# Norms of k from the diagonal of K K^T, entered into the decay product as a per-row scalar

### What does this kernel compute?

```python
q, k, v = silu(causal_conv4(x @ W_qkv))           # per head of 128
q = q * rsqrt(sum(q*q) + 1e-6); k = k * rsqrt(sum(k*k) + 1e-6)
for t in range(256):
    state = state * exp(g_t)
    delta = beta_t * (v_t - k_t @ state)
    state = state + outer(k_t, delta)
    o_t = q_t @ state
out = (rms_norm(o) * (1 + norm_w) * silu(z)) @ W_out.T
```

### What was edited?

The squares and the ones-products of k are dropped, on ScalarE and TensorE. Sums of squares of k are taken by VectorE from the diagonal blocks of K K^T in PSUM, times the identity, with the sum along the row as a second result (`k_squares`, before each `decayed`), and turned into reciprocals. The decays no longer hold the norm in their exponent; the product of decays and K K^T, two `tensor_tensor` instructions for both value heads, becomes four `scalar_tensor_tensor`, one for each head and block column, with the reciprocal as scalar. `bias_j` goes. The norm of k that scales v is taken a slot later, in `k_norms`.

```diff
                 def kq_sums(it, z_before):
-                    wait(pe, kq_sq, it, 2)
+                    wait(pe, kq_cv, it, 2)
+                    wait(pe, kq_sq, it, 1)
...
-                    for ct, sq in ((0, junk[:, :]), (1, cbuf[:, 0, :, :].rearrange("p b t -> p (b t)"))):
-                        for i in range(4):
-                            ins = mm(bank[0][:, 4 * ct + i:4 * ct + i + 1], sq[:, i * P:(i + 1) * P], onesc[:, :],
-                                     start=True, stop=True)
+                    for i in range(4):
+                        ins = mm(bank[0][:, i:i + 1], junk[:, i * P:(i + 1) * P], onesc[:, :], start=True, stop=True)
...
                 def step1(it, bi):
-                    wait(pe, a_ab, it, 2 * bi)
+                    wait(pe, a_ab, it, bi)
...
-                def norms(it):
+                def q_norms(it):
...
+                    a(lns[:, 0, s4], bank[0][:, 0:4], ACT.Ln, bias=epsb[:, 1:2]).then_inc(b_ln.sem, 1)
+                    wait(act, b_ln, it, 1)
+                    a(rq[:, s4], lns[:, 0, s4], ACT.Exp, scale=-0.5).then_inc(b_rq.sem, 1)
+
+                def k_norms(it):
...
+                    wait(act, k_dg, it, 4)
+                    a(lns[:, 1, s4], ssk[:, s4], ACT.Ln).then_inc(b_lk.sem, 1)
+                    wait(act, b_lk, it, 1)
                     wait(act, r_1, it.at(-4), 2)
                     a(nk[:, s4], lns[:, 1, s4], ACT.Exp, scale=0.5).then_inc(b_nk.sem, 1)
-                    a(rq[:, s4], lns[:, 0, s4], ACT.Exp, scale=-0.5).then_inc(b_rq.sem, 1)
...
                 def decays(it, bi):
-                    wait(act, b_bias, it, 1)
...
-                        a(E[:, bi, v, 0:S], GB[:, it.s % 2, 2 * bi + v, :], ACT.Exp, bias=biasJ[:, v, t:t + 1])\
+                        a(E[:, bi, v, 0:S], GB[:, it.s % 2, 2 * bi + v, :], ACT.Exp, bias=TG[:, t, h:h + 1])\
...
-                def square_kq(it, ct):
+                def square_q(it):
...
                 def slot(it):
-                    norms(i2)
+                    q_norms(i2)
+                    k_norms(i1)
...
-                    square_kq(i3, 0)
+                    square_q(i3)
...
-                    square_kq(i3, 1)
...
-                def bias_j(it):
...
+                def k_squares(it, bi):
+                    t = 2 * batch(it, bi)
...
+                    wait(dve, a_pe, it, bi + 1)
+                    for c, kk in ((0, bank[2][:, S:S + P]), (1, bank[3][:, P:2 * P])):
+                        v_.scalar_tensor_tensor(out=dgj[:, c, :], in0=kk, scalar=EPS, in1=ident[:, :], op0=ALU.add,
+                                                op1=ALU.mult, accum_out=ssk[:, t + c:t + c + 1]).then_inc(k_dg.sem, 1)
+                    wait(dve, k_dg, it, 2 * bi + 2)
+                    v_.reciprocal(kin[:, t:t + 2], ssk[:, t:t + 2]).then_inc(k_inv.sem, 1)
 
                 def decayed(it, bi):
+                    k_squares(it, bi)
...
-                    for lo, w, ps in ((0, S, bank[2][:, :]), (S, P, bank[3][:, 0:S])):
-                        e = E[:, bi, :, lo:lo + w].unsqueeze(2).to_broadcast([P, 2, 2, w])
-                        kk = ps.rearrange("p (a i) -> p a i", a=2).unsqueeze(1).to_broadcast([P, 2, 2, w])
-                        o = AB[:, 2 * b:2 * b + 2, 2 * lo:2 * lo + 2 * w].rearrange("p v (a i) -> p v a i", a=2)
-                        v_.tensor_tensor(o, e, kk, ALU.mult).then_inc(a_ab.sem, 1)
+                    wait(dve, k_inv, it, bi + 1)
+                    for c, lo, w, ps in ((0, 0, S, bank[2][:, :]), (1, S, P, bank[3][:, 0:S])):
+                        for v in range(2):
+                            e = E[:, bi, v, lo:lo + w].unsqueeze(1).to_broadcast([P, 2, w])
+                            o = AB[:, 2 * b + v, 2 * lo:2 * lo + 2 * w].rearrange("p (a i) -> p a i", a=2)
+                            ins = v_.scalar_tensor_tensor(out=o, in0=ps.rearrange("p (a i) -> p a i", a=2),
+                                                          scalar=kin[:, 2 * b + c:2 * b + c + 1], in1=e,
+                                                          op0=ALU.mult, op1=ALU.mult)
+                    ins.then_inc(a_ab.sem, 1)
...
                 def slot(it):
-                    bias_j(i2)
```

More of the change, by code:

```diff
@@ L155, in block_kernel @@
         rq = sb("rq", [P, NT])
-        biasJ = sb("biasJ", [P, 2, NT])
+        ssk = sb("ssk", [P, NT])
+        kin = sb("kin", [P, NT])
+        dgj = sb("dgj", [P, 2, P])
         ssO = sb("ssO", [P, NT])
@@ L210, in block_kernel @@
         kq_si = Signal(sem("kq_si"), 2)
-        kq_sq = Signal(sem("kq_sq"), 2)
+        kq_sq = Signal(sem("kq_sq"), 1)
         kq_ss = Signal(sem("kq_ss"), 1)
@@ L223, in block_kernel @@
         b_rq = Signal(sem("b_rq"), 1)
-        b_bias = Signal(sem("b_bias"), 1)
+        b_lk = Signal(sem("b_lk"), 1)
+        k_dg = Signal(sem("k_dg"), 4)
+        k_inv = Signal(sem("k_inv"), 2)
         g_mask = Signal(sem("g_mask"), 2)
@@ L227, in block_kernel @@
         a_pe = Signal(sem("a_pe"), 2)
-        a_ab = Signal(sem("a_ab"), 4)
+        a_ab = Signal(sem("a_ab"), 2)
         l_st = Signal(sem("l_st"), 16 * NQ)
@@ L343, in blocks_out @@
                     seen()
-                    wait(sp, a_ab, it, 4)
+                    wait(sp, a_ab, it, 2)
                     seen()
@@ L517, in phase0 @@
                     wait(pe, y_dg, it, 3)
-                    wait(pe, a_ab, it, 4)
+                    wait(pe, a_ab, it, 2)
                     wait(pe, y_3, it, bi)
@@ L721, in norms @@
                     s4 = slice(4 * it.s, 4 * it.s + 4)
-                    wait(act, b_bias, it.at(-4), 1)
+                    wait(act, c_ev, it.at(-4), 4)
                     wait(act, kq_ss, it, 1)
-                    a(lns[:, :, s4], bank[0][:, 0:8].rearrange("p (a t) -> p a t", a=2), ACT.Ln, bias=epsb[:, 1:2])\
-                        .then_inc(b_ln.sem, 1)
+                    a(lns[:, 0, s4], bank[0][:, 0:4], ACT.Ln, bias=epsb[:, 1:2]).then_inc(b_ln.sem, 1)
                     wait(act, b_ln, it, 1)
+                    a(rq[:, s4], lns[:, 0, s4], ACT.Exp, scale=-0.5).then_inc(b_rq.sem, 1)
+                def k_norms(it):
+                    if not it.live:
+                        return
+                    s4 = slice(4 * it.s, 4 * it.s + 4)
+                    wait(act, b_nk, it.at(-4), 1)
+                    wait(act, k_dg, it, 4)
+                    a(lns[:, 1, s4], ssk[:, s4], ACT.Ln).then_inc(b_lk.sem, 1)
+                    wait(act, b_lk, it, 1)
                     wait(act, r_1, it.at(-4), 2)
                     a(nk[:, s4], lns[:, 1, s4], ACT.Exp, scale=0.5).then_inc(b_nk.sem, 1)
-                    a(rq[:, s4], lns[:, 0, s4], ACT.Exp, scale=-0.5).then_inc(b_rq.sem, 1)
                 def decays(it, bi):
@@ L733, in decays @@
                         return
-                    wait(act, b_bias, it, 1)
+                    if (it.n, it.s) == (0, 0):
+                        act.wait_ge(s_tg, 1)
                     wait(act, g_mask, it, 2)
-                    wait(act, a_ab, it.at(-1), 2 * bi + 2)
+                    wait(act, a_ab, it.at(-1), bi + 1)
                     t = 4 * it.s + 2 * bi
                     for v in range(2):
-                        a(E[:, bi, v, 0:S], GB[:, it.s % 2, 2 * bi + v, :], ACT.Exp, bias=biasJ[:, v, t:t + 1])\
+                        h = 2 * it.n + v
+                        a(E[:, bi, v, 0:S], GB[:, it.s % 2, 2 * bi + v, :], ACT.Exp, bias=TG[:, t, h:h + 1])\
                             .then_inc(e_ex.sem, 1)
-                        a(E[:, bi, v, S:3 * P], GM[:, 2 * bi + v, :], ACT.Exp, bias=biasJ[:, v, t + 1:t + 2])\
+                        a(E[:, bi, v, S:3 * P], GM[:, 2 * bi + v, :], ACT.Exp, bias=TG[:, t + 1, h:h + 1])\
                             .then_inc(e_ex.sem, 1)
@@ L768, in tap_kq @@
                         wait(act, t_kq, it.n, 1)
-                        wait(act, kq_ss, it, 0)
+                        wait(act, kq_si, it.at(-1), 2)
                     else:
@@ L782, in silu_kq @@
                     a(KQ[:, b:b + 2, ct, :], cbuf[:, 0, :, :], ACT.Silu).then_inc(kq_si.sem, 1)
-                def square_kq(it, ct):
+                def square_q(it):
                     if not it.live:
                         return
-                    wait(act, kq_si, it, ct + 1)
+                    wait(act, kq_si, it, 1)
                     wait(act, kq_ss, it, 0)
                     b = 2 * (it.s % 2)
-                    o = junk[:, :].rearrange("p (b t) -> p b t", b=2) if ct == 0 else cbuf[:, 0, :, :]
-                    a(o, KQ[:, b:b + 2, ct, :], ACT.Square).then_inc(kq_sq.sem, 1)
+                    a(junk[:, :].rearrange("p (b t) -> p b t", b=2), KQ[:, b:b + 2, 0, :], ACT.Square)\
+                        .then_inc(kq_sq.sem, 1)
                 def tap_v(it, vt):
@@ L993, in weights_o @@
                                          ALU.mult).then_inc(wo_sc.sem, 1)
-                def bias_j(it):
+                def k_squares(it, bi):
```

(13 more changed lines are left out.)

### What did one profiled run look like?

The page is one execution under the profiler, slowest core; times in us unless marked ns, Lnnn a source line. Parts: engine busy times, 40 slices in busy tenths (PEclk is TensorE's granted clock), DMA queues, the critical chain, the costliest instruction groups (busy, mean ns, idle before and its releaser), DMA issues. The chain is left out here.

```text
span 2463.7 us, 43348 instructions
## 1 busy us (share of the span) xinstructions
PE 2218.4 (90%) x13764; PEld 1703.3 (69%) x13764; DVE 1407.1 (57%) x2557; ACT 1380.8 (56%) x3307; POOL 1301.4 (53%) x4298
## 2 busy tenths in 40 slices
PE   2579999999999999999999999999999999968863
PEld 1257777777777777777777777777777777755552
DVE  5346666666666666666666666666666666553101
ACT  3446666666666666666666666666666666531110
POOL 1166556666655656566666565666556665602002
PEclk8679999999999999999999999999999999987986
DMA  1222222222222222221222222222222222130123
GB/s 40 86 58 51 54 52 52 55 52 52 55 55 57 56 48 57 56 55 48 56 51 59 52 61 49 52 56 57 54 52 54 52 53 50 35 110 34 39 79 107
DMA packets 267378, 138.86 MB, mean 56 GB/s; under 512 B 214832, under 2 KB 233232, under 8 KB 267024
## 3 DMA queue, kind: packets, MB, share of 16 engines
q1 hardware_dynamic: 239760, 64.79, 11.9%
q10 hardware_dynamic: 25856, 67.11, 9.8%
q0 software_dynamic: 1536, 4.20, 0.5%
HBM read 110.62 MB, written 25.43 MB: 55 GB/s over the span
## 5 line engine op out<-in xcount | busy, mean ns | idle before, releaser
L1225 POOL TENSOR_TENSOR tmpL<-AL,XL 128x60 f32<-128x60 f32 (+24 forms) x1984 | 561.5, 283 | 624.3 <-DMA AL<-a_blocks 473.9
L1229 POOL TENSOR_TENSOR XL<-XL,tmpL 128x60 f32<-128x60 f32 (+24 forms) x1984 | 577.3, 291 | 155.4
L1024 DVE SCALAR_TENSOR_TENSOR cbuf<-bank,ckq,cbuf 128x510 f32<-128x510 f32 (+2 forms) x384 | 286.7, 747 | 98.4 <-ACT cbuf L773 89.0
L1024 DVE SCALAR_TENSOR_TENSOR cbuf<-bank,cv,cbuf 128x510 f32<-128x510 f32 (+2 forms) x384 | 286.3, 745 | 17.0 <-ACT cbuf L800 6.0
L1108 DVE STREAM_TRANSPOSE X<-Y 32x256 f32<-32x256 f32 x192 | 83.3, 434 | 314.8 <-DMA Y<-x_blocks 310.8
L614 PE MATMUL bank<-wo,zs 128*128 128x256 f32 x1024 | 245.7, 383 | 1.1 <-DVE zs L1081 0.9
L1019 DVE TENSOR_TENSOR AB<-E,bank 128x1024 f32<-128x1024 f32 (+1 forms) x256 | 231.8, 947 | 6.0 <-PE bank L511 3.7
L773 ACT ACTIVATE cbuf<-bank,ckq 128x512 f32<-128x512 f32 x128 | 87.9, 687 | 258.0 <-PE bank L415 246.0
L521 PE MATMUL bank<-X,AB 128*128 128x64 f32 x1024 | 163.9, 313 | 59.5 <-DVE X L1108 58.8
L415 PE MATMUL bank<-xnT,wkq 128*128 128x512 f16 x768 | 191.9, 387 | 15.7 <-DVE cbuf L1024 13.7
L614 PEld LDWEIGHTS bank<-wo,zs 128*128 128x128 f32 x1024 | 184.8, 190 | 21.3 <-issue 1.4
(11 more groups left out here) (183 smaller groups left out, 4449.3 us busy)
## 6 DMA issues: line engine op xcount, KB each, us to landing
GB<-g_rows ACTq DMA_DIRECT2D x64, 512.0 KB, 4.8
AL<-a_blocks ACTq DMA_DIRECT2D x64, 512.0 KB
a_blocks<-AB SPq DMA_DIRECT2D x256, 32.0 KB, 1.7
x_blocks<-XL SPq DMA_DIRECT2D x64, 128.0 KB, 4.3
Y<-x_blocks SPq DMA_DIRECT2D x256, 32.0 KB, 2.3
AB<-in_W SPq DMA_DIRECT2D x12, 352.0 KB, 3.9
wst<-in_Wkq SPq DMA_DIRECT2D x16, 256.0 KB, 3.6
wst<-in_Wv SPq DMA_DIRECT2D x16, 256.0 KB, 2.5
```

What stands on the lines that cost most here:

```text
L1024: ins = v_.scalar_tensor_tensor(out=c, in0=ps[:, :, 0:S - d], scalar=taps[:, 3 - d:4 - d], in1=c, op0=ALU.mult, op1=ALU.add)
L1225: g_.tensor_tensor(t, a_blk[:, j, j + 1:BLK].unsqueeze(1).to_broadcast([P, k, m]), XL[:, r, 0:k, j].unsqueeze(2).to_broadcast([P, k, m]), ...
L1229: ins = g_.tensor_tensor(o, o, t, ALU.subtract)
```

### How fast was the old version?

| | before |
|---|---|
| time, median of 3 (lowest to highest) | 2473.86 us (2470.72 to 2474.07) |
| profiled execution: time / span | 2465.47 us / 2463.7 us |
| TensorE matmul busy | 2218.4 us (90%) |
| VectorE busy | 1407.1 us (57%) |
| ScalarE busy | 1380.8 us (56%) |
| GpSimd busy | 1301.4 us (53%) |
| 300 to 2000 us: TensorE busy | 1659.60 of 1700 us |

### What was predicted before the run?

TensorE was taken to bound the slots, with a path from AB to X beside it with hardly any slack. About 1.1 us more a slot, 64 x 1.1 = 70 us, gave 2545 us, range 2465 to 2605.

### Faster or slower?

The kernel now needs 1.4% more time.

| | before | after |
|---|---|---|
| time, median of 4 (lowest to highest) | 2473.97 us (2470.72 to 2476.11) | 2509.13 us (2492.47 to 2517.27) |
| ratio after / before, 95% interval | | 1.0135 [1.0074, 1.0195] |
| profiled execution: time / span | 2465.47 / 2463.7 us | 2516.6 / 2514.9 us |
| TensorE matmul busy | 2218.4 us (90%) | 2170.2 us (86%) |
| VectorE busy | 1407.1 us (57%) | 1516.6 us (60%) |

Slower by 35 us. The two profiled executions lie 51 us apart, more than the medians, so what is read from the traces is somewhat larger than the 35 us. TensorE has less to do and the kernel takes longer, so the time must be in waiting. First, what the changed work costs: groups by shape of the kernel after, 300 to 2000 us, the rows that answer to the earlier trace rows.

The account below looks back on a forecast made before the run.

Parts of the forecast that it names:

- VectorE's delay: VectorE's work ahead of AB: each of two batches 1.6 us longer, AB ready about 2.7 us later in every slot.
- TensorE's saving: One half of the ones-products taken off TensorE: 1.03 us a slot, 66 us over 64 slots.
- Hardly any slack: Path beside TensorE from AB through DRAM, AL load and Y to X: X there half a microsecond before the next slot.
- The busy time of the split product: VectorE's two products of 1.21 + 0.68 us, as four, should cost 0.6 us more.
- sums and reciprocal: VectorE's two diagonal sums and the reciprocal, estimated to add about 1.0 us.
- The idle time ahead of the taps: VectorE's idle 0.51 us before the taps, said to absorb part of the first batch's delay.
- Most of the freed 1.03 us is eaten by direct stalls: On TensorE: later second K K^T product and late taps of v for its transposes eat most of the freed 1.03 us.
- The second K K^T product: On TensorE: said to be held up by VectorE's later first batch; no size of its own.
- Y sometimes overtakes the AL load: Inverses' return: a later AL load sometimes lets Y return ahead, clearing that wait; about 1.1 us more a slot, not 2.7.

### Why the prediction had the direction right and the size wrong

The forecast was 2545 us, 71 us slower; measured were 2509.13 us, 35 us slower.

**The main cause.** The change puts 1.23 us more work on VectorE in each of two batches per slot, ahead of AB, the product of decays and K K^T. The diagonal blocks of AB go out to DRAM, come back with the AL load, are inverted and return as X, on which the next slot of TensorE starts. Averaged over the slots, the AL load goes out 19.59 us after the start of a slot instead of 18.25, 1.34 us later, and X is ready 13.5 us behind it with the change as without. TensorE now waits for X at the end of nearly every slot, 48 times between 300 and 2000 us instead of 27 and for 92.0 us instead of 40.4, so the slot became as long as this path: 33.12 us instead of 32.27. VectorE's half alone, with TensorE's work kept, took 1.0185 times the kernel before; TensorE's and ScalarE's half alone took 0.9725 times. Were they to add, the change would gain 0.9%; together they lose 1.35%, because with VectorE's delay in place the freed time of TensorE turns into waiting. With the load of the blocks cut to a quarter that wait for X is gone, and the same change makes the kernel 54 us faster (2357.94 to 2303.83 us), though in part by a higher granted clock.

**TensorE's saving, 1.03 us a slot, 66 us in all: right in the sum, with some luck.** With only the ones-products and the square of k left out the kernel took 2395.38 us, 2.75% less, 68 us on 2465.34. But the 1.03 us are busy time that overlaps the next product; from the first ones-product of k to the next product it was 0.89 us (1243.21 to 1244.10 in the trace before). And 0.52 us a slot went into a longer wait for X. TensorE's other products made up for it: they ran faster, at a granted clock of 0.95 instead of 0.93, for a reason that no run here isolates.

**"Hardly any slack" on the path from AB to X: right.** In the kernel before X was ready at 31.78 us of a slot of 32.27 on average, the half microsecond that the prediction read in one slot. What it left out is that the path begins with TensorE's own products up to K K^T. With TensorE's half alone the second K K^T came 0.52 us earlier in the slot (10.27 us instead of 10.79) and so did the AL load, which is how the slots could get shorter without slack.

**VectorE's delay, 1.6 us a batch and 2.7 us at AB: the mis-sized term.** Measured were 1.23 us a batch and 1.85 us at AB from the start of the first batch, and 1.34 us at the AL load, half of the 2.7. The busy time of the split product was forecast well (0.6 us more, measured 0.55), but successive instructions overlap: the four have 2.44 us of busy time in 2.19 us, the two had 1.89 in 1.81, so 0.38 us showed. The diagonal sums took 0.28 us each with 0.21 us from start to start, so sums and reciprocal came to 0.84 us until the products start, where 1.0 was put. The idle time ahead of the taps absorbed its half microsecond, as forecast. The products of the slot up to the second K K^T also came 0.39 us earlier than before (10.40 us instead of 10.79).

**"Most of the freed 1.03 us is eaten by direct stalls": right in size, but not the cause.** TensorE was idle 0.33 us a slot ahead of the transposes of v and 0.11 us ahead of the first product that reads D, which came late behind ScalarE. A product that starts late also overlaps less with the one ahead of it: counted from the end of one product to the end of the next, idle time left out, these two took 0.42 us a slot more than before (1.25 and 1.15 us instead of 1.02 and 0.96). Together that is 0.86 us. But where a slot ends in a wait for X, such a stall only shortens that wait. With the product put back as two instructions and the diagonal sums kept, the wait at the transposes of v was 0.8 us in total instead of 16.6, and the kernel still lost TensorE's saving: 2479.18 us, 1.0039 times the kernel before. The second K K^T product was hardly held up, 0.2 us in total between 300 and 2000 us.

**Y sometimes overtakes the AL load, which takes the 2.7 us down to about 1.1 us a slot: wrong.** The figure of 1.1 was set between the full delay and none, not worked out from a row, and its reason did not occur. In each of 45 slots, before and after, Y was issued behind the AL load, and from the AL load to X it took 13.53 us before and 13.47 after, so nothing was cleared. Slots with a long wait (4.63 us, inverses sent out after the AL load) and a short one (0.56 us, sent out ahead of it) do alternate, but they alternated before the change as well. Measured are 35 / 64 = 0.55 us a slot by the medians, and 0.86 us between the two traces. What kept it under 1.1 is the smaller delay, 1.34 us, less the half microsecond that X had to spare before.

**The clock was left out.** The forecast took TensorE's work at one speed, and the granted clock between 300 and 2000 us was 0.93 before and 0.95 after. With the AL load cut to a quarter the one-column products come ahead of a fall of the clock, and with half of them there is none (last section). That their number decides it isn't shown: in the kernel after with the dropped ones-products put back the clock was 0.96.

**What stays open.** Whether the AL load cut to a quarter helps more because Y meets less traffic or because the inverses start sooner was not tried apart.

### What carries over to other kernels?

Before moving work off the busiest engine onto one that is half idle, find whose data that engine's next stage starts on, and follow it back: work put on the idle engine ahead of that data (here 1.23 us in each of two batches ahead of AB, from which X is made over two trips through DRAM) can cost more than the busiest engine is spared (1.03 us a slot by its busy time). Test the two halves of such a change alone; they needn't add. A copy or a broadcast load on the way back can be worth more than either: cutting the AL load to a quarter, in which three quarters of the inverses are not computed from their blocks, so that it is a test and no remedy, took 4.4% off the kernel before, and with it out of the way the change gained 2.3%.

### What did the runs show of the hardware that was not expected?

**The clock falls in a TensorE that the profile shows without idle time.** Windows of the kernel before with the AL load cut to a quarter; TensorE is busy in the whole of every stretch (first figure after the length), the granted clock is the third figure from the end. From 1151.49 to 1153.43 it runs the eight pairs of ones-products.

```profile
1150.00:1152.00 2.00, 2.00 (x22) 1.81 (x20) 0.78 (x3) 1.24 (x4) 1.61 (x6) 1.00 0.38 131
1152.00:1154.00 2.00, 2.00 (x20) 2.00 (x20) 0.00 (x0) 1.98 (x6) 1.61 (x6) 1.00 0.01 2
1154.00:1156.00 2.00, 2.00 (x13) 2.00 (x13) 0.26 (x1) 1.88 (x8) 1.61 (x6) 0.57 0.00 0
1156.00:1158.00 2.00, 2.00 (x5) 0.94 (x5) 0.69 (x1) 2.00 (x7) 1.59 (x6) 0.58 0.28 95
1158.00:1160.00 2.00, 2.00 (x17) 1.92 (x16) 0.78 (x3) 0.63 (x2) 1.55 (x6) 1.00 0.52 166
```

The clock goes from 1.00 to close on 0.50, the 1.2 GHz level, and K K^T takes 1.88 us instead of 1.02. With the change and the same load, half of the ones-products precede the same point of the slot (1173.10 to 1174.15), and the clock stays at 1.00:

```profile
1173.00:1175.00 2.00, 2.00 (x20) 1.93 (x19) 0.68 (x3) 1.98 (x8) 1.69 (x5) 1.00 0.00 0
1175.00:1177.00 2.00, 2.00 (x13) 1.44 (x12) 0.69 (x1) 1.90 (x6) 1.61 (x6) 1.00 0.00 0
```

Over 300 to 2000 us the clock was 0.95 there with TensorE busy 1699.72 us, and 1.00 here with 1670.20 us. So half of the ones-products go with no fall in this pair of kernels; with the full load the order is not the same, 0.95 with half of them (the kernel after) and 0.96 with all of them put back. In the kernel after itself the clock fell in the wait of 4.63 us: it was 0.83 from 1231.00 to 1235.20, and 0.50 from 1235.20 to 1239.00, when TensorE worked again.

The Trainium skill, "TensorE: Matmul & The Clock Gate", Part 1, says that the throttled clock is the default and that activity releases it, with 1.2 and 2.4 GHz as the two states. The fall in the long wait agrees, with 0.50 behind it. The fall above comes with TensorE busy 2.00 of 2.00 us in the stretches ahead of it by the profile, and that sentence of the page does not tell of such a fall.

**Y waits beside a load from another queue.** In the kernel after, Y issued at 1258.74, 2.64 us behind the AL load of 1256.10, was transposed at 1266.93, 8.2 us later; Y issued at 1229.55, 10.7 us behind its AL load, at 1233.87, 4.3 us later. Over 45 slots of that kernel it was 9.96 us (the median of 24 slots) where Y was issued up to 2.7 us behind the AL load, and 3.40 us (21 slots) where it was issued about 10 us behind it. The Trainium skill, "DMA: Bandwidth & Descriptors", section "Issuing engines are not separate DMA queues", says that transfers started by different engines run on the same 16 DMA engines and interleave; these times agree with that.
